# Residual sums written to the output early, and the expert rows added to them by accumulating transfers

### Which function is being tuned?

```python
x = x + _layernorm(_L0_attn_ref(_layernorm(x), w_qkv, w_out))
x = x + _layernorm(_L0_ffn_ref(_layernorm(x), norm_scale, gate_w, gate_b, mlp1_w, mlp1_b, mlp2_w, mlp2_b))

def _L0_ffn_ref(x, ...):              # x: 8 x 2048 x 1024, float32
    ms = jnp.mean(x * x, axis=-1, keepdims=True)
    t = x * jax.lax.rsqrt(ms + EPS) * norm_scale
    # logits = t @ gate_w + gate_b; top 2 of 8 experts, softmax of the two gives w
    # per expert: h = swiglu(t @ w1 + b1);  y += w * (h @ w2 + b2)
    return x + y
```

### What does the change do?

The residual sums go to the output tensor y instead of x1, and x1b with its loads is gone. At the end each normed tile zin is added to its 128 rows of y by an indirect transfer with `compute_op=OP.add`, issued by Pool; a table of row numbers (ridx) is made at the start. The plain stores of y are gone; SyncE waits for the sixteen accumulating transfers. The memory addresses of zin are as they were.

```diff
-    x1_d = nc.dram_tensor("x1", [S, D], F32)
...
+    ridx = sb("ridx", [128, NT], I32)
...
     def sp_x1(e, tt):
         e.wait_ge(x1_ok, tt + 1)
-        e.dma_start(out=x1_d[tt * 128:(tt + 1) * 128, :], in_=xbuf(tt)).then_inc(x1_st[tt % 2], 16)
+        e.dma_start(out=y_d[tt * 128:(tt + 1) * 128, :], in_=xbuf(tt)).then_inc(x1_st[tt % 2], 16)
...
+        e.iota(ridx[:, :], [[128, NT]], channel_multiplier=1).then_inc(iota_ok, 1)
...
-        e.wait_ge(iota_ok, 9)
+        e.wait_ge(iota_ok, 10)
...
     def sp_moe(e):
         for i in range(2):
             e.wait_ge(x1_st[i], 8 * NT)
-        for tt in range(NT):
-            if tt == 0:
-                e.wait_ge(cp_ok, NP * (NB - 1))
-            elif tt == 8:
-                e.wait_ge(l_ok, (NB - 1) * U)
-            elif tt == 12:
-                e.wait_ge(up_mm, (NB - 1) * U + 1)
-            e.dma_start(out=x1b[tt][:, :], in_=x1_d[tt * 128:(tt + 1) * 128, :]).then_inc(x1_in[tt // 4], 16)
         e.wait_ge(zt_st, 16 * NB)
         for tt in range(NT):
             e.dma_start(out=zin[tt][:, :], in_=zt_d[tt * 128:(tt + 1) * 128, :]).then_inc(z_in[tt], 16)
-        for tt in range(NT):
-            e.wait_ge(out_ok, tt + 1)
-            e.dma_start(out=y_d[tt * 128:(tt + 1) * 128, :], in_=x1b[tt][:, :]).then_inc(out_st, 16)
         e.wait_ge(out_st, 16 * NT)
...
         for tt in range(NT):
-            e.wait_ge(x1_in[tt // 4], 64)
             e.wait_ge(zn_ok, tt + 1)
-            e.tensor_tensor(x1b[tt][:, :], x1b[tt][:, :], zin[tt][:, :], OP.add).then_inc(out_ok, 1)
+            e.indirect_dma_start(out=y_d[:, :], out_offset=bass.IndirectOffsetOnAxis(ap=ridx[:, tt:tt + 1], axis=0),
+                                 in_=zin[tt][:, :], in_offset=None, compute_op=OP.add).then_inc(out_st, 16)
```

More of the change, by code:

```diff
@@ L999, in build_nc @@
     rhs = at("rhs", [128, 2 * NT * 6 * NB], BF16, spare + 32768 + 16384)
-    x1_at = [spare + i * 4096 for i in range(8)] + [spare + 32768 + 16384 + i * 4096 for i in range(4)] + \
-        [base + i * 4096 for i in range(4)]
     z_at = [base + 16384 + i * 4096 for i in range(4)] + [dn0 + 32768 + i * 4096 for i in range(8)] + \
         [dn0 + i * 4096 for i in range(4)]
-    x1b = [at(f"x1b{i}", [128, D], F32, x1_at[i]) for i in range(NT)]
     zin = [at(f"zin{i}", [128, D], F32, z_at[i]) for i in range(NT)]
@@ L1046, in build_nc @@
     zt_st = sem("zt_st")
-    x1_in, z_in = [sem(f"x1{i}_in") for i in range(C)], [sem(f"z{i}_in") for i in range(NT)]
-    zv_ok, zi_ok, zm_ok, zn_ok, out_ok, out_st = sem("zv_ok"), sem("zi_ok"), sem("zm_ok"), sem("zn_ok"), sem("out_ok"), sem("out_st")
+    z_in = [sem(f"z{i}_in") for i in range(NT)]
+    zv_ok, zi_ok, zm_ok, zn_ok, out_st = sem("zv_ok"), sem("zi_ok"), sem("zm_ok"), sem("zn_ok"), sem("out_st")
     def b8(t, n=NT):
```

### Where does the old version spend its time?

How to read it: one execution, slowest core, us unless ns; L and a number is a source line. 1 busy time by engine, 2 the same in 40 slices (tenths; PEclk the granted TensorE clock), 3 DMA queues, 4 the chain that set the end, 5 groups by cost and what they waited for, 6 DMA issues and landing times.

```text
span 1937.0 us, 29220 instructions; the slowest of 8 cores (1898.3 to 1937.0 us)
## 1 busy us (share of the span) xinstructions
PE 1554.0 (80%) x8168; PEld 764.6 (39%) x8168; DVE 1197.5 (62%) x2066; ACT 742.6 (38%) x1383; POOL 608.9 (31%) x493
## 2 busy tenths in 40 slices
PE   3777868777788887763999899789879899999950
PEld 1333334334344443442444444344434344444420
DVE  5455666655666667456666576566646566767537
ACT  1244555445456665750223233222222223323215
POOL 3000000000000001001465465455525465656417
PEclk9888998888889998865999999999989899999875
DMA  9999999999999997581556853988898794562177
GB/s 182 140 125 120 127 133 137 132 138 144 143 135 137 137 137 153 215 196 65 109 83 193 183 83 79 301 211 218 216 229 243 197 317 93 125 221 37 23 242 306
DMA packets 98392, 310.21 MB, mean 160 GB/s; under 512 B 40704, under 2 KB 46848, under 8 KB 90304
## 3 DMA queue, kind: packets, MB, share of 16 engines
q0 software_dynamic: 78352, 244.73, 68.4%
q1 hardware_dynamic: 19888, 63.62, 9.8%
HBM read 951.88 MB, written 116.92 MB: 552 GB/s over the span
## 4 chain that ended last, share of the span: by engine, by line
PE 30%; DMA 13%; POOL 4%; issue 3%; DVE 2%; DVEq 1%; ACT 1%; POOLq 0%; ACTq 0%; SPq 0%
PE psU L1210 19%; PE psY L1231 9%; DMA wupa<-wub,dni 9%; DMA wdn<-wdb,dni 4%; POOL wdn L1087 1%; PE psV L1220 1%; POOL x1b L1153 1%; POOL wupc L1087 1%; PE psV L1190 1%; POOL xtm L1091 1%; POOL b1bc L1087 1%; DVEq L1494 0%; DMA zt<-ysb,sidx 0%; PE psY L1167 0%; DVEq L1378 0%
## 5 line engine op out<-in xcount | busy, mean ns | idle before, releaser
L530 DVE TENSOR_REDUCE mxv<-psS 128x1 f32<-128x512 f32 (+1 forms) x448 | 252.3, 574 | 192.5 <-PE psS L888 96.2
L1210 PE MATMUL psU<-wupa,xfm 128*128 128x512 bf16 x1248 | 293.9, 390 | 59.8 <-DMA wupa<-wub,dni 58.3
L1246 ACT ACTIVATE gt<-gt 128x512 f32<-128x512 f32 x156 | 98.2, 630 | 595.1 <-DVE gt L1467 595.1
L731 ACT ACTIVATE attnT<-psTT 128x512 bf16<-128x512 f32 x448 | 223.0, 506 | 224.5 <-PE psTT L914 105.2
L1231 PE MATMUL psY<-wdn,hf 128*128 128x512 bf16 x1248 | 299.4, 383 | 7.7 <-DMA wdn<-wdb,dni 5.5
L1210 PE MATMUL psU<-wupc,xfm 128*128 128x512 bf16 x1248 | 286.6, 383 | 0.0
L1467 DVE TENSOR_TENSOR gt<-psU,b1bc 128x512 f32<-128x512 f32 x156 | 107.8, 691 | 257.1 <-PE psU L1210 255.2
L819 PE MATMUL psPP<-t1fm,wqk 128*128 128x512 bf16 x512 | 204.7, 423 | 32.5 <-DVE kaug L523 22.0
L453 POOL TENSOR_SCALAR xre<-xre,ost 128x1024 f32<-128x1024 f32 x12 | 34.1, 2843 | 599.6 <-ACT ost L772 599.6
L1511 DVE COPY wupc<-wupc 128x8192 bf16 x76 | 174.6, 2297 | 64.9 <-DMA wupc<-wuc,sti 38.1
L911 PE MATMUL psTT<-qaug,kaug 128*128 128x512 bf16 x448 | 161.5, 361 | 65.4 <-ACT attnT L731 34.0
(11 more groups left out here) (281 smaller groups left out, 2095.6 us busy)
## 6 DMA issues: line engine op xcount, KB each, us to landing
wub<-wua POOLq DMA_DIRECT2D x8, 4096.0 KB, 383.3
wdb<-wdn POOLq DMA_DIRECT2D x8, 4096.0 KB, 425.6
xln<-x SPq DMA_DIRECT2D x18, 512.0 KB, 13.7
zt<-xln SPq DMA_DIRECT2D x16, 512.0 KB, 13.3
x1b<-x SPq DMA_DIRECT2D x16, 512.0 KB, 11.2
zin<-zt SPq DMA_DIRECT2D x16, 512.0 KB, 12.1
y<-x1b SPq DMA_DIRECT2D x16, 512.0 KB, 2.7
xre<-x SPq DMA_DIRECT2D x14, 512.0 KB, 20.2
```

What stands on the lines that cost most here:

```text
L530: e.tensor_reduce(mxv[:, m:m + 1], psS[:, b0:b0 + w], AX.X, OP.max).then_inc(mx_ok, 1)
L731: e.activation(attnT[:, (u % NA) * W + qs:(u % NA + 1) * W], psT[u % 2][:, qs:512], AF.Exp).then_inc(p_ok, 1)
L1210: mm = e.matmul(psU[n % 2][:, g * 512:(g + 1) * 512], xfm[b % 2][:, kc * B:(kc + 1) * B], w[:, w0 + kc * 1024 + g * 512:w0 + kc * 1024 + ( ...
```

### How fast was the old version?

| | |
|---|---|
| median of 3 runs | 1936.7 us |
| profiled execution | 1938.53 us |
| its span, slowest core (core 5) | 1937.0 us |
| spans of the 8 cores | 1898.3 to 1937.0 us |
| TensorE busy | 1554.0 us (80%) |
| VectorE busy | 1197.5 us (62%) |
| ScalarE busy | 742.6 us (38%) |
| Pool busy | 608.9 us (31%) |
| last matmul of the experts ends | about 1870 us |
| x1b loads, 16 x 512 KB, issued | 1841.0 to 1851.0 us |
| zin loads, 16 x 512 KB, issued | 1880.6 to 1890.6 us |

### What happened to the run time?

New time over old: 1.0137, so slower.

The changed kernel is slower. The ratio of its time to that of the kernel before is 1.0137 (95% interval 1.0111 to 1.0164), which is 26.5 us on 1936.8 us and puts it at 1963.3 us. The profiled execution took 1966.75 us. The slowest core is now core 6, with a span of 1965.2 us.

A forecast was written before the change was run, and what follows sets the result against it. TensorE bounds the kernel until the last expert rows, then a tail of about 63 us follows. First add at 1892, plus 13 for zin loads, 16 x 2.4 for adds and 2 for the last landing: 1945 us, range 1926 to 1964.

The forecast's parts named there:

- the tail turns from bound by Pool to bound by DMA: Tail behind the last expert rows: Pool's additions, 2.31 us each, stop setting the pace, DMA does; tail 8 us longer.
- one add takes 2.4 us of the engines: Sixteen accumulating transfers at the end: each costs the DMA engines 2.4 us, at least 2.0 and at most 5.2.
- a plain transfer runs at 348 to 385 GB/s: Tail: plain loads ran at 348 GB/s; about 5 MB of outstanding zin loads at 385 GB/s take 13 us.
- VectorE could go faster without Pool's additions: Norms in the tail: without Pool's additions VectorE can go at 1.84 us a tile.
- storing the residual sums in y early costs nothing: Stores of residual sums before the tail: writing to y instead of x1 is the same traffic, counted as nothing.
- nothing waited for the loads of x1b: Stretch before the tail: in this core nothing waited for these loads, so removing them was counted as nothing.
- The rival, 1927 us: Tail: transfers overlap so well that only Pool's issue paces them, 1927 us, faster by 0.5%; chance of faster 0.29.

### Why the prediction had the direction and missed the size

The forecast was 1945 us, 8 us above the kernel before and with a tail of 71 us in core 5; the measured time is 1963.3 us, 26.5 us above it.

**The main cause.** The changed kernel is 1.4% slower because an accumulating transfer of 512 KB has to bring two streams through the DMA engines, the tile from SBUF and the rows of y from DRAM, in a tail (the stretch behind the last expert block) where those engines had little time to spare. Alone on the chip one took 2.50 us (210 GB/s), and beside a neighbouring core that was adding too 3.26 us (161 GB/s), where a plain transfer took 1.25 us (419 to 420 GB/s). With nothing changed but the addition left out of the sixteen transfers, the median tail of the eight cores fell from 84.8 us to 54.3 us and the time to 1926.0 us, 0.9956 of the kernel before. With the missing stream put back as plain loads from DRAM, the tail was 82.6 us again and the time 1953.9 us, 1.0073 of the kernel before; the changed kernel stands at 1.0137, and what makes the rest of that difference is open.

How much room there was, core 5 of the kernel before shows, in the first half of its tail and in the second (length, busy time of PE, PEld, DVE, ACT and POOL, granted clock, DMA share, GB/s):

```profile
1884.00:1910.00 26.00, 0.00 (x0) 0.00 (x0) 23.35 (x42) 12.99 (x24) 13.13 (x6) 0.50 1.01 380
1915.00:1937.00 22.00, 0.00 (x0) 0.00 (x0) 13.53 (x27) 11.11 (x19) 18.92 (x9) 0.50 0.54 221
```

Only after 1915, under Pool's pace, were the DMA engines half idle. Counted in streams of 512 KB the tail had 32 before, sixteen loads and sixteen stores, and has 48 now; at 1.25 us each that is an estimated 40 us and 60 us of the engines' time. With the 10 us from the start of the tail to the first stretch above, and a few for the last landing, a tail that only the engines at their full rate bound comes to some 70 to 75 us by this estimate; the three shortest after the change were 74.0 to 76.2 us.

The Trainium skill, DMA: Bandwidth & Descriptors, section SDMA does more than copy, says that the DMA engines have a unit in the data path that reduces two streams element by element. By that two streams have to pass for one result, and the halved rate here, 210 against 420 GB/s, agrees.

**That the tail turns from bound by Pool to bound by DMA: right.** Before, Pool's additions came every 2.31 us. After, Pool built a transfer in 1.56 us and, once the adds had begun, waited up to 4.7 us for a normed tile, the chain that ended last stood 47 us waiting for loads of zin (the tiles to be normed), and the DMA share of core 6 was 0.99 to 1.07 in each ten microseconds from 1890 to 1950.

**That one add takes 2.4 us of the engines: right for a core alone, and the term that was mis-sized for the rest.** It was taken from one transfer that ran alone, whose two microseconds at 233 and 160 GB/s come to 2.67 us for 512 KB if redone; it measured 2.50 us alone, but 3.26 us when the neighbouring core was adding too. Sixteen times 0.86 us are 14 us. Cores 0 and 1, which went through the tail side by side, had 84.9 and 90.2 us, 14 and 19 us above the 71 us of the forecast; the forecast was made for core 5, and its tail was 88.1 us. The pair's earlier core fared better: cores 2, 4 and 7 began their tails 14 to 24 us before their neighbours and had 74.0 to 76.2 us, their neighbours 84.6 to 88.1 us. With all adds held back until the loads had landed, the two kinds of work stand apart: a core's adds kept 210 GB/s beside a neighbour that was still loading, while those loads fell to 215 GB/s, and two cores that were both adding had about 160 each. So the change cost 11 to 16 us of tail in cores 2, 4 and 7 and 21 to 27 us in the five others, and it is the slow ones that set the time.

The Trainium skill, HBM Reference, section Specifications (TRN2), says that the two cores of a domain share its bandwidth, a core alone getting about 425 GB/s and each of two about 358. The traces agree with the first by 419 GB/s. Beside a neighbour they show less than the second where loads and stores are mixed, 324 and 322 GB/s in cores 0 and 1 at once, and in another pair 413 and 233; here the measurement decides.

**That a plain transfer runs at 348 to 385 GB/s: too low, and of little weight.** Alone it ran at 419 GB/s. The zin loads that were outstanding when the adds began were counted rightly as work for the same engines: with all adds held back until the loads had landed, the median tail was 88.0 us against 84.8.

**That VectorE could go faster without Pool's additions: right, and worth nothing.** Its last instruction of a tile took up to 2.17 us under Pool's additions and 0.16 us without them, but in core 6 VectorE then waited 38.0 us in all for zin. The Trainium skill, SBUF — State Buffer, section Who interferes with whom, says that a VectorE instruction with two inputs in SBUF contends with a GpSimd instruction that reads SBUF; this instruction has two such inputs, and the trace agrees.

**That storing the residual sums in y early costs nothing: right, within 0.4%.** Done alone it gave a ratio of 1.0005 (0.9966 to 1.0044).

**That nothing waited for the loads of x1b: right for core 5, of which it was said, and wrong for others, in the changed kernel's favour.** These loads of the residual sums ran beside the last expert block and are gone now. In core 5 the last addition of bias rows waited for TensorE, and the last two adds into zt lay 13.5 us apart before and 12.5 after. In cores 0 and 1 it was 16.7 and 17.0 us against 12.4 and 12.5, and in core 0 of the kernel before VectorE waited 9.7 us for the bias rows of the last block. With the loads put back into the changed kernel the interval was 14.0 to 16.7 us again. The gain is too small to show in the time.

**The rival, 1927 us, was a time for transfers that only Pool's issue paces.** It needed an add no dearer for the DMA engines than a plain store, and the adds cost twice that. With plain stores in their place the kernel took 1926.0 us, but that it comes so near is partly luck: the transfers then followed each other every 1.9 to 2.3 us, close to the 2.0 of the rival, while Pool built one in 0.95 us and the DMA engines of core 6 were full.

**What stays open.** The median tail grew by 22.0 us and the last block fell by about 2 us, which makes 20 of the 26.5 us. Part of the rest is that the slowest cores have the longer tails (core 5 grew by 24.9 us, core 1 by 27.0). Averaged over five runs of the changed kernel and 27 of the kernel before, cores 0, 1, 3, 5 and 6 ended 22 to 28 us later and cores 2, 4 and 7 ended 12 to 14 us later, much as their tails grew. Core 6, the slowest on average in both, ended 27.9 us later, while its tail grew by 21.3 us in the profiles. It also began its tail 8 us later in the one profile after than in the one before. Over the profiles of the experiments that start lay between 1865.9 and 1876.9 us without order, and it is not known whether any of it belongs to the change.

### What carries over to other kernels?

Adding by a transfer into DRAM is not free arithmetic: here it cost the DMA engines what two plain transfers of the same size cost, so it can pay only where those engines have that time to spare. To judge such a change, count the streams in the stretch, before and after, and set them against the DMA share there, part by part: the kernel before stood at 1.01 in the first half of its tail and at 0.54 in the second, and sixteen more streams did not fit into what was idle. And take a transfer's rate from a stretch in which the neighbouring core does the same, since one that runs alone is the best case.

### What did the runs show that was not expected?

- The cores go in pairs. A core's adds ran at 161 GB/s while its neighbour was adding (cores 0 and 1) and at 210 alone, and mixed loads and adds rose from 177 to 277 GB/s in core 6 at core 7's end and from 185 to 265 in core 3 at core 2's.
- The sum of a pair was about the same for different work: 646 GB/s for plain loads and stores in cores 0 and 1, 646 in cores 6 and 7, and 640 for two cores adding, if each counted byte of an add stands for two. How the sum was divided was not: 324 to 322, but also 413 to 233.
- A tile copied from SBUF to SBUF beside a plain store, with only the store going to DRAM, ran at 421 and 419 GB/s in cores 0 and 1 at once, against 324 and 322 with a load from DRAM in place of the copy.
- Pool takes longer to build an accumulating transfer of 128 rows than a plain one to the same rows, 1.56 against 0.95 us.
